# One ring of two tiles for all whole products of a recommender tower, and the direct sum moved up

## The chip, the core and the metric

The kernel runs on one core of a Trainium2 chip. The metric is the device time of one execution in microseconds (us); smaller is better. The core has five engines that run side by side and meet only at semaphores: TensorE (PE, matrix products; its weight loads are shown as PEld), VectorE (DVE), ScalarE (ACT), GpSimd (POOL) and SyncE (SP, which only issues transfers here). TensorE writes its sums to PSUM; everything else lies in SBUF.

## The reference

1024 samples; for each, one row of 32 numbers from each of 32 embedding tables. On these 32 x 32 values a compressed interaction network of three layers runs, then a small MLP. Cut to what matters:

```python
e = stack([tbl_f[ids[:, f]] for f in range(32)], axis=1)          # (1024, 32, 32) = x, dims (b, m, d)
z0 = relu(einsum('bhd,bmd,ohm->bod', x,  x, W0) + b0)             # 128 outputs: 64 go on as h1, 64 are "direct"
z1 = relu(einsum('bhd,bmd,ohm->bod', h1, x, W1) + b1)             # 128 outputs: 64 go on as h2, 64 are "direct"
z2 = relu(einsum('bhd,bmd,ohm->bod', h2, x, W2) + b2)             # 1 output
z  = concat(direct0, direct1, z2).sum(-1)                         # (1024, 129)
y  = relu(relu(concat(z, dense_ctx) @ W_top1 + b_top1) @ W_top2 + b_top2) @ W_top3
```

## The kernel before, in words

The 1024 x 32 columns (sample, d) are cut into 32 chunks of 1024 columns. For each chunk the rows x are gathered (8 indirect transfers, issued by POOL, line 371), stored to DRAM and read back in four rolled copies (`x_roll`, two slots). A layer's einsum is then: products of two rows, made elementwise by an engine, and a matmul of these product tiles with the weights. Product tiles are made two at a time, as 128 x 2048.

In layer 0 of a chunk two such pairs of tiles are "whole": fp32 products that TensorE multiplies as fp32 (`products0` on DVE, `layer0` on PE, k = 0 and 1). In layer 1, again two pairs are whole (`products1`, `layer1`), and six more, named A10, A12, A20, A22, A30, A32, are "split": DVE makes the product into `raw` (line 606), ACT rounds it to `prod_hi` (line 1009), and a subtraction makes the rest `prod_lo`; for A12, A22 and A30 DVE subtracts (`split_rest`, line 613), for A10, A20 and A32 POOL does (`lo`, line 384). TensorE then takes twelve 512-column matmuls for each split pair, four of each kind (hi x hi, lo x hi, hi x lo). One factor of the split products comes from PSUM: ACT copies the rolled h1 to `mlp_ps` (line 1026), and `products0` reads x from `mlp_ps` too (line 1032). `products1` reads `h_roll` and `x_roll`, both in SBUF. `sum_direct` (line 629) sums the direct outputs of the chunk before over d.

The order on each engine is written out by hand in its `step`; 4 chunks are written out, the loop body has 4 more, and 4 stand behind the loop. Engines are in-order. In step c, DVE makes layer 0 of chunk c + 1 and then layer 1 of chunk c; PE does `layer0(c+1, 0)`, the last split pair A32 of chunk c - 1, `layer0(c+1, 1)`, `layer1(c, 0)`, `layer1(c, 1)` and then A10 to A30 of chunk c.

Whole products are numbered: in step c they are `first0(c+1)`, `first0(c+1)+1` (layer 0) and then `first1(c)`, `first1(c)+1` (layer 1), four a chunk. `prod_ready` counts those made, `prod_used` those that PE has multiplied. Where they lie before the change:

```python
        pairs0 = prod[:, 0, :, :], raw[:, RAW_SLOT[A22], :, :]
        pairs1 = prod[:, 0, :, :], prod[:, 1, :, :]
```

So the second pair of layer 0 lies in a slot of `raw` which A22 also uses. The wait ahead of the second layer 1 product is `prod_used >= first1(c) - 2`, the use of the same slot one chunk earlier.

POOL's `lo` waits, besides for its data, for a semaphore named as its `window`, which sets beside which DVE instructions it runs. POOL's gathers for the chunk three ahead stand between its three subtractions: six, one, one.

Of the kernel before, what the change touches and what calls it, by code (L numbers as in the profile page):

```python
# [27 lines left out]
ALU = mybir.AluOpType  # L28
# [12 lines left out]
GATHERS = PART // DIM  # L41
# [37 lines left out]
    return c * (PAIRS0 + WHOLE1) + PAIRS0 + (0 if is_last(c) else PAIRS0)  # L79


def used_before(c, r):

    return SPLIT1 * c + (-1, 0, -3, -2, 1, 2)[r]
# [39 lines left out]
    return sum(LO_PER_CHUNK + (0 if pool_makes_last_lo(k) else LO_EXTRA) for k in range(c)) + LO_ORDER[r]  # L124

def build_tower(nc, gather_ids, row_base, table, w0, w0_swapped, w1_whole, w1_split, w2, b0, b1, b2,
                dense_t, wt1a, wt1b, bt1, wt2, bt2, wt3, out):  # L130
    with ExitStack() as ctx:
# [52 lines left out]
        top_a = sb("top_a", [P, BATCH])  # L184
        top_b = x_base

        x_base1 = raw[:, RAW_SLOT[A20], 0, :]

        pairs0 = prod[:, 0, :, :], raw[:, RAW_SLOT[A22], :, :]
        pairs1 = prod[:, 0, :, :], prod[:, 1, :, :]  # L190
        early = raw[:, 0:2, :, :].rearrange("p s k (t n) -> p (s k t) n", n=P)
        w0_swap, w16_raw, w16_swap, w16_rest = [
            early[:, 4 * k:4 * k + n, :] for k, n in enumerate((ROLLS, QUADS // 2, QUADS // 2, QUADS // 2))]
# [146 lines left out]
        def _(pool):  # L340
# [46 lines left out]
            def step(c, u, group):  # L387
                if is_last(c):
                    pool.wait_ge(x_copied, CHUNKS - 2)
                    nc.gpsimd.memset(top_b[:, :], 0.0).then_inc(top_b_zeroed, 1)  # L390
                if not_first(c) and pool_makes_last_lo(c - 1 if isinstance(c, int) else c):
                    lo(c - 1, A32, lo_ready, lo_count(c - 1, A30), lo32_ready)
                ahead = UNROLL - 1
                more = not isinstance(c, int) or c + ahead < CHUNKS
                after = c + ahead, (u + ahead) % UNROLL, group if u == 0 else group + 1
                if more:
                    gather(*after, range(0, 6))
                if not isinstance(c, int) or c + 2 < CHUNKS:
                    lo(c, A10, raw16_ready, c + 3, lo10_ready)
                else:  # L400
                    lo(c, A10, prod_ready, first1(c) + WHOLE1, lo10_ready)
                if more:
                    gather(*after, range(6, 7))
                if is_first(c):
                    lo(c, A20, lo_ready, lo_count(c, A12), lo20_ready)
                else:
                    lo(c, A20, direct_summed, c, lo20_ready)
                if more:
                    gather(*after, range(7, GATHERS))
                if u == 0 and (not isinstance(c, int) or c + UNROLL < CHUNKS):  # L410
# [108 lines left out]
        def _(dve):  # L519
# [14 lines left out]
            def twice(ap):  # L534
                return ap.unsqueeze(1).to_broadcast([P, PAIR, CHUNK])

            def whole(to, in0, in1):

                nc.vector.tensor_tensor(to, in0, in1, ALU.mult).then_inc(prod_ready, 1)  # L539

            def product16(c, u, group):

# [6 lines left out]
            def products0(c, u, group):  # L549
                s = u % 2  # L550

                copied = not_first(c, 2)
                base = mlp_ps[:, :] if copied else x_base[:, :] if is_first(c) else x_base1
                if copied:
                    dve.wait_ge(x_copied, c - 1)
                else:
                    dve.wait_ge(x_base_loaded, (c + 1) * 16)
                if is_first(c):

                    dve.wait_ge(x_roll_loaded[s][0], 16)  # L560
                    nc.vector.tensor_tensor(prod[:, 0, 0, :], x_base[:, :], x_roll[:, s, 0, :], ALU.mult
                                            ).then_inc(first_tile_ready, 1)
                    dve.wait_ge(x_roll_loaded[s][1], 16)
                    nc.vector.tensor_tensor(prod[:, 0, 1, :], x_base[:, :], x_roll[:, s, 1, :], ALU.mult
                                            ).then_inc(prod_ready, 1)
                for k in range(1 if is_first(c) else 0, PAIRS0):
                    for b in range(k * PAIR, (k + 1) * PAIR):
                        dve.wait_ge(x_roll_loaded[s][b], (c - s + 2) * 8)
                    if k == 0:
                        wait(dve, prod_used, first0(c) - 1)  # L570
                    elif not_first(c, 2):
                        dve.wait_ge(lo_ready, lo_count(c - 2, A22))
                    elif not_first(c):
                        dve.wait_ge(prod_used, PAIRS0)
                    whole(pairs0[k], twice(base), x_roll[:, s, k * PAIR:(k + 1) * PAIR, :])

            def split_rest16(c):

# [5 lines left out]
            def split_product(c, u, r):  # L584
# [8 lines left out]
                    dve.wait_ge(lo_ready, lo_count(c, A12))  # L593
                elif is_first(c):
                    dve.wait_ge(w1_ready, 1)
                    if r == A20:
                        dve.wait_ge(prod_ready, first0(c + 1) + PAIRS0)
                elif r == A12 and pool_makes_last_lo(c - 1 if isinstance(c, int) else c):
                    dve.wait_ge(lo32_ready, c)
# [55 lines left out]
            def step(c, u, group):  # L655
# [20 lines left out]
                split_rest(c, A22)  # L676
# [70 lines left out]
        def _(pe):  # L747
# [10 lines left out]
            def whole(ps, n, pair, weights, start=False, stop=False):  # L758
# [38 lines left out]

# [440 lines left out]
```

## Time and profile before

| | |
|---|---|
| median of 3 runs | 1119.52 us (1116.32 to 1120.87) |
| the profiled execution: its own time / span | 1119.52 us / 1117.7 us |
| PE busy | 1072.2 us, 3690 matmuls |
| DVE busy | 1057.7 us, 580 instructions |
| POOL busy | 900.2 us, 372 instructions |
| ACT busy | 722.5 us, 613 instructions |
| mean granted clock of TensorE | 0.992 |

The span runs from the first to the last instruction; the device time holds 1.8 us more around it. A row of the timeline gives start, duration, engine, line, operation, output and inputs, how many instructions are merged (x2), and in brackets for how long the engine stood idle before it and what ended that. Durations of DVE instructions in a row overlap by about 0.08 us, so the distance between two starts is what one costs. The ends of matmuls are modelled.

### The profile page before, as it was taken

How to read it: one execution, taken by the hardware profiler on the slowest of the kernel's cores; microseconds unless marked ns; L12 is line 12 of the kernel's file. 1: busy time of each engine (PE TensorE's matmuls, PEld its weight loads, DVE VectorE, ACT ScalarE, POOL GpSimd, SP SyncE). 2: the span in 40 equal slices, each digit the busy share in tenths (PEclk: the TensorE clock that was granted, in tenths of full speed). 3: DMA queues.
4: the chain of work that ended last, by engine and by line, in shares of the span. 5: the costliest groups of instructions: out<-in, count | busy, mean ns of one | idle time of the engine just before them, and what ended most of it. 6: DMA issues, size and time to landing. Idle time of an engine off the chain costs nothing.

```text
span 1117.7 us, 12296 instructions
## 1 busy us (share of the span) xinstructions
PE 1072.2 (96%) x3690; PEld 684.5 (61%) x3690; DVE 1057.7 (95%) x580; ACT 722.5 (65%) x613; POOL 900.2 (81%) x372
## 2 busy tenths in 40 slices
PE   3789999999999999999999999999999999999997
PEld 1356666666666666666666666666666666666665
DVE  1599999999999999999999999999999999999983
ACT  0267766666776666677666667766666776666765
POOL 6578998989899898989989898998889899854330
PEclk9889999999999999999999999999999999999999
DMA  6755444555544455545445555444555554444300
GB/s 189 209 174 168 131 144 136 161 179 154 169 135 143 135 158 178 170 151 138 142 137 155 177 172 150 141 139 139 155 175 174 149 150 129 145 147 137 97 1 0
DMA packets 73577, 162.98 MB, mean 146 GB/s; under 512 B 14785, under 2 KB 39874, under 8 KB 73554
## 3 DMA queue, kind: packets, MB, share of 16 engines
q1 hardware_dynamic: 53026, 148.09, 42.5%
q10 hardware_dynamic: 12336, 10.39, 2.9%
q0 software_dynamic: 8192, 4.21, 2.3%
q8 instruction: 11, 0.18, 0.1%
q14 instruction: 12, 0.10, 0.0%
HBM read 95.52 MB, written 8.39 MB: 93 GB/s over the span
## 4 chain that ended last, share of the span: by engine, by line
PE 26%; DVE 25%; issue 18%; DMA 10%; ACT 10%; POOL 4%; ACTq 4%; SPq 2%; POOLq 1%; DVEq 1%
PE z_ps L749 26%; DVE raw L606 10%; DVE prod L539 7%; DMA x_roll<-x_dram 5%; POOL prod_lo L384 4%; ACTq L1043 3%; ACT prod_hi L1009 3%; ACT mlp_ps L1026 3%; DMA gathered<-in_table,rows_sb 3%; DVE prod_lo L613 2%; DVE raw L539 2%; DVE top_a L629 2%; DMA x_dram<-gathered 1%; DMA x_part<-x_dram 1%; ACT h_roll L975 1%
## 5 line engine op out<-in xcount | busy, mean ns | idle before, releaser
L384 POOL TENSOR_TENSOR prod_lo<-raw,prod_hi 128x2048 fp32r<-128x2048 f32 x94 | 433.8, 4615 | 108.4 <-DVE prod_lo L613 29.5
L371 POOL DMA_INDIRECT gathered<-in_table,rows_sb x256 | 444.7, 1737 | 65.4 <-issue 59.4
L1009 ACT CAST prod_hi<-raw 128x2048 fp32r<-128x2048 f32 x192 | 366.7, 1910 | 130.0 <-DVE raw L606 116.2
L606 DVE TENSOR_TENSOR raw<-mlp_ps,x_roll 128x2048 f32<-128x2048 f32 x192 | 430.1, 2281 | 1.6 <-ACT mlp_ps L1026 1.5
L749 PE MATMUL z_ps<-prod,w_sb 128*128 128x512 f32 x768 | 343.2, 596 | 5.7 <-DVE prod L539 5.3
L749 PE MATMUL z_ps<-prod_hi,w_hi 128*128 128x512 f32 x776 | 265.6, 422 | 13.1 <-POOL prod_lo L384 12.8
L613 DVE TENSOR_TENSOR prod_lo<-raw,prod_hi 128x2048 fp32r<-128x2048 f32 x98 | 250.0, 2578 | 0.0
L749 PEld LDWEIGHTS z_ps<-prod,w_sb 128*128 128x128 f32 x768 | 146.5, 191 | 168.0 <-issue 160.8
L749 PE MATMUL z_ps<-prod_hi,w_lo 128*128 128x512 f32 x776 | 245.4, 396 | 0.0
L749 PE MATMUL z_ps<-prod_lo,w_hi 128*128 128x512 f32 x776 | 245.3, 396 | 0.0
L1026 ACT COPY mlp_ps<-h_roll 128x1024 f32<-128x1024 f32 x96 | 97.5, 1016 | 167.0 <-DVE raw L539 164.7
L749 PEld LDWEIGHTS z_ps<-prod_hi,w_hi 128*128 128x128 f32 x776 | 144.2, 189 | 71.3 <-POOL prod_lo L384 23.9
L749 PEld LDWEIGHTS z_ps<-prod_hi,w_lo 128*128 128x128 f32 x776 | 146.2, 188 | 35.6
L749 PEld LDWEIGHTS z_ps<-prod_lo,w_hi 128*128 128x128 f32 x776 | 146.3, 188 | 35.5
L539 DVE TENSOR_TENSOR prod<-h_roll,x_roll 128x2048 f32<-128x2048 f32 x64 | 143.6, 2285 | 0.2 <-PE z_ps L749 0.2
L749 PE MATMUL z_ps<-raw,w_sb 128*128 128x512 f32 x256 | 116.9, 600 | 2.7 <-DVE raw L539 2.7
L749 PEld LDWEIGHTS z_ps<-raw,w_sb 128*128 128x128 f32 x256 | 49.0, 192 | 53.9 <-issue 47.3
L975 ACT ACTIVATE h_roll<-z_ps,b_sb 64x1024 f32<-64x1024 f32 x64 | 71.1, 1110 | 9.1 <-PE z_ps L749 7.5
L539 DVE TENSOR_TENSOR raw<-mlp_ps,x_roll 128x2048 f32<-128x2048 f32 x30 | 68.5, 2282 | 1.1 <-DMA x_roll<-x_dram 1.0
L539 DVE TENSOR_TENSOR prod<-mlp_ps,x_roll 128x2048 f32<-128x2048 f32 x30 | 68.4, 2278 | 0.6 <-DMA x_roll<-x_dram 0.6
L992 ACT ACTIVATE h<-z_ps,b_sb 64x512 f32<-64x512 f32 x64 | 43.7, 683 | 22.4 <-PE z_ps L749 21.6
L982 ACT ACTIVATE direct<-z_ps,b_sb 64x1024 f32<-64x1024 f32 x32 | 35.7, 1116 | 6.9 <-DVE top_a L629 6.3
(75 smaller groups left out, 421.0 us busy)
## 6 DMA issues: line engine op xcount, KB each, us to landing
x_roll<-x_dram SPq DMA_DIRECT2D x128, 512.0 KB, 5.4
x_base<-x_dram SPq DMA_DIRECT2D x31, 512.0 KB
h_roll<-h_roll SPq DMA_DIRECT2D x32, 448.0 KB, 3.5
h_roll<-h_roll SPq DMA_DIRECT2D x32, 384.0 KB, 4.4
h_roll<-h_roll SPq DMA_DIRECT2D x32, 320.0 KB, 4.9
x_dram<-gathered SPq DMA_DIRECT2D x64, 128.0 KB, 1.7
twice<-raw ACTq DMA_DIRECT2D x128, 64.0 KB, 2.1
h_roll<-h_roll SPq DMA_DIRECT2D x32, 192.0 KB, 5.0
```

The source lines that it names most:

```text
L371: nc.gpsimd.indirect_dma_start(gathered[:, u, g * DIM:(g + 1) * DIM], None, table, bass.IndirectOffsetOnAxis(ap=rows_sb[:, col:col + 1], a ...
L384: nc.gpsimd.tensor_tensor(prod_lo[:, LO_SLOT[r], :, :], raw[:, RAW_SLOT[r], :, :], prod_hi[:, HI_SLOT[r], :, :], ALU.subtract).then_inc(re ...
L539: nc.vector.tensor_tensor(to, in0, in1, ALU.mult).then_inc(prod_ready, 1)
L606: nc.vector.tensor_tensor(raw[:, RAW_SLOT[r], :, :], twice(mlp_ps[:, :]), x_roll[:, s, k:k + PAIR, :], ALU.mult).then_inc(raw_ready, 1)
L613: nc.vector.tensor_tensor(prod_lo[:, LO_SLOT[r], :, :], raw[:, RAW_SLOT[r], :, :], prod_hi[:, HI_SLOT[r], :, :], ALU.subtract).then_inc(lo ...
L749: return nc.tensor.matmul(*args, **kw)
L975: nc.scalar.activation(h_roll[half * HID:(half + 1) * HID, 0, :], z0_ps[0:HID, :], ACT.Relu, bias=b0_sb[0:HID, :]).then_inc(h1_ready, 1)
L982: nc.scalar.activation(direct[0:HID, s, :], z0_ps[HID:P, :], ACT.Relu, bias=b0_sb[HID:P, :]).then_inc(direct0_ready, 1)
L992: nc.scalar.activation(h2[half * HID:(half + 1) * HID, :], z1_of(c)[0:HID, half * BANK:(half + 1) * BANK], ACT.Relu, bias=b1_sb[0:HID, :]) ...
L1009: nc.scalar.copy(prod_hi[:, HI_SLOT[r], :, :], raw[:, RAW_SLOT[r], :, :]).then_inc(hi_ready, 1)
L1026: nc.scalar.copy(mlp_ps[:, :], h_roll[:, a, :]).then_inc(roll_copied[a - 1], 1)
L1043: act.dma_start(twice16[copy * rows:(copy + 1) * rows, t * PART:(t + 1) * PART], raw16[t:P:2, :]).then_inc(twice16_ready, 16)
```

## The change

All whole products, of layer 0 and of layer 1, lie in the two slots of `prod`, taken in turn by their number, and product n waits until product n - 2 has been used. `raw` is left to the split products, and A22 loses its wait on `prod_used`. `sum_direct` moves from behind `split_rest(A12)` to right behind `products1`. On POOL the subtraction of A10 now waits for `direct_summed` (before: for `raw16_ready`), that of A20 for `lo_ready` of A12 (before: for `direct_summed`), and the gathers are split five, one, two.

```diff
-        pairs0 = prod[:, 0, :, :], raw[:, RAW_SLOT[A22], :, :]
-        pairs1 = prod[:, 0, :, :], prod[:, 1, :, :]
...
+def slot0(c, u):
+    return first0(c if isinstance(c, int) else u + UNROLL) % RING
+def slot1(c, u):
+    return first1(c if isinstance(c, int) else u + UNROLL) % RING
...
                 if more:
-                    gather(*after, range(0, 6))
-                if not isinstance(c, int) or c + 2 < CHUNKS:
-                    lo(c, A10, raw16_ready, c + 3, lo10_ready)
+                    gather(*after, range(0, 5))
+                if is_first(c):
+                    lo(c, A10, prod_ready, first1(c) + WHOLE1, lo10_ready)
                 else:
-                    lo(c, A10, prod_ready, first1(c) + WHOLE1, lo10_ready)
+                    lo(c, A10, direct_summed, c, lo10_ready)
                 if more:
-                    gather(*after, range(6, 7))
-                if is_first(c):
-                    lo(c, A20, lo_ready, lo_count(c, A12), lo20_ready)
-                else:
-                    lo(c, A20, direct_summed, c, lo20_ready)
+                    gather(*after, range(5, 6))
+                lo(c, A20, lo_ready, lo_count(c, A12), lo20_ready)
                 if more:
-                    gather(*after, range(7, GATHERS))
+                    gather(*after, range(6, GATHERS))
...
-            def whole(to, in0, in1):
-                nc.vector.tensor_tensor(to, in0, in1, ALU.mult).then_inc(prod_ready, 1)
+            def whole(n, slot, in0, in1):
+                wait(dve, prod_used, n - RING + 1)
+                nc.vector.tensor_tensor(prod[:, slot % RING, :, :], in0, in1, ALU.mult).then_inc(prod_ready, 1)
...
-                if r == A22 and not is_last(c):
-                    dve.wait_ge(prod_used, first0(c + 1) + PAIRS0)
...
-                    if k == 0:
-                        dve.wait_ge(prod_used, first1(c) - 1)
-                    elif not_first(c):
-                        dve.wait_ge(prod_used, first1(c) - 2 if not is_last(c) else first1(c))
-                    whole(pairs1[k], twice(h_roll[:, 0, :]),
+                    whole(first1(c) + k, slot1(c, u) + k, twice(h_roll[:, 0, :]),
...
                 if not_first(c):
                     products1(c, u)
+                    sum_direct(*later(c, u, group, -1))
                 if not isinstance(c, int) or c + 2 < CHUNKS:
                     product16(*later(c, u, group, 2))
                 split_product(c, u, A20)
                 split_product(c, u, A22)
                 split_rest(c, A12)
-                if not_first(c):
-                    sum_direct(*later(c, u, group, -1))
```

What stands on DVE in step 3 before, from the first product of layer 1 to A30 (`h_roll` products are `products1`, `raw16` is `product16`, `top_a` is `sum_direct`):

```order
L539 TENSOR_TENSOR prod<-h_roll,x_roll 128x2048 [waits prod_used,h1_ready]
L539 TENSOR_TENSOR prod<-h_roll,x_roll 128x2048 [waits prod_used]
L546 TENSOR_TENSOR raw16<-gathered,x_part16 128x256 [waits twice16_ready,x_part16_loaded,gather_done0]
L606 TENSOR_TENSOR raw<-mlp_ps,x_roll 128x2048 [waits lo20_ready,roll_copied2]
L606 TENSOR_TENSOR raw<-mlp_ps,x_roll 128x2048 [waits prod_used,lo_ready,roll_copied2]
L613 TENSOR_TENSOR prod_lo<-raw,prod_hi 128x2048 [waits split_used,hi_ready]
L629 TENSOR_REDUCE top_a<-direct 128x4x8 [waits direct1_ready,direct0_ready]
L606 TENSOR_TENSOR raw<-mlp_ps,x_roll 128x2048 [waits lo10_ready,roll_copied3]
```

and the same place after it:

```order
L545 TENSOR_TENSOR prod<-h_roll,x_roll 128x2048 [waits prod_used,h1_ready]
L545 TENSOR_TENSOR prod<-h_roll,x_roll 128x2048 [waits prod_used]
L627 TENSOR_REDUCE top_a<-direct 128x4x8 [waits direct1_ready,direct0_ready]
L552 TENSOR_TENSOR raw16<-gathered,x_part16 128x256 [waits twice16_ready,x_part16_loaded,gather_done0]
L604 TENSOR_TENSOR raw<-mlp_ps,x_roll 128x2048 [waits lo20_ready,roll_copied2]
L604 TENSOR_TENSOR raw<-mlp_ps,x_roll 128x2048 [waits lo_ready,roll_copied2]
L611 TENSOR_TENSOR prod_lo<-raw,prod_hi 128x2048 [waits split_used,hi_ready]
L604 TENSOR_TENSOR raw<-mlp_ps,x_roll 128x2048 [waits lo10_ready,roll_copied3]
```

The sum has moved over four instructions; the second product keeps a wait on `prod_used`, with another value (`first1(c)` in place of `first1(c) - 2`).

On POOL, step 28 before (the last chunk that still gathers), from the subtraction of A32 of chunk 27 on:

```order
L384 TENSOR_TENSOR prod_lo<-raw,prod_hi 128x2048 [waits lo_ready,split_used,hi_ready]
L371 DMA gathered<-in_table,rows_sb 128x32 [waits late_copied,rows_made,ids_loaded]
L371 DMA gathered<-in_table,rows_sb 128x32 x5
L384 TENSOR_TENSOR prod_lo<-raw,prod_hi 128x2048 [waits raw16_ready,split_used,hi_ready]
L371 DMA gathered<-in_table,rows_sb 128x32 [waits late_copied,rows_made,ids_loaded]
L384 TENSOR_TENSOR prod_lo<-raw,prod_hi 128x2048 [waits direct_summed,split_used,hi_ready]
L371 DMA gathered<-in_table,rows_sb 128x32 [waits late_copied,rows_made,ids_loaded]
```

and after it:

```order
L392 TENSOR_TENSOR prod_lo<-raw,prod_hi 128x2048 [waits lo_ready,split_used,hi_ready]
L379 DMA gathered<-in_table,rows_sb 128x32 [waits late_copied,rows_made,ids_loaded]
L379 DMA gathered<-in_table,rows_sb 128x32 x4
L392 TENSOR_TENSOR prod_lo<-raw,prod_hi 128x2048 [waits direct_summed,split_used,hi_ready]
L379 DMA gathered<-in_table,rows_sb 128x32 [waits late_copied,rows_made,ids_loaded]
L392 TENSOR_TENSOR prod_lo<-raw,prod_hi 128x2048 [waits lo_ready,split_used,hi_ready]
L379 DMA gathered<-in_table,rows_sb 128x32 [waits late_copied,rows_made,ids_loaded]
L379 DMA gathered<-in_table,rows_sb 128x32
```

One gather has moved from ahead of A10's subtraction to behind A20's, and both subtractions wait for another DVE instruction.

## Rows read from the trace of the kernel before

**Rows 1.** The page, busy time: us, share of the span, instructions.

```profile
PE 1072.2 (96%) x3690; PEld 684.5 (61%) x3690; DVE 1057.7 (95%) x580; ACT 722.5 (65%) x613; POOL 900.2 (81%) x372
```

**Rows 2.** The waits: engine, line, releaser: us in total, times, longest.

```profile
PE z_ps L749 <- POOL prod_lo L384: 12.8, 24, 3.4
```

**Rows 3.** Timeline of DVE, one chunk: start us, us, instruction, xcount.

```profile
498.24 2.28 DVE L613 TENSOR_TENSOR prod_lo<-raw,prod_hi 128x2048 fp32r<-128x2048 f32 x1
...
533.24 2.27 DVE L539 TENSOR_TENSOR prod<-mlp_ps,x_roll 128x2048 f32<-128x2048 f32 x1
...
537.79 0.69 DVE L581 TENSOR_TENSOR hi_lo<-twice,hi_lo 64x512 fp32r<-64x512 f32 x1
...
538.93 4.49 DVE L606 TENSOR_TENSOR raw<-mlp_ps,x_roll 128x2048 f32<-128x2048 f32 x2
543.34 4.49 DVE L539 TENSOR_TENSOR prod<-h_roll,x_roll 128x2048 f32<-128x2048 f32 x2
547.74 0.42 DVE L546 TENSOR_TENSOR raw<-gathered,x_part 128x256 f32<-128x256 f32 x1
548.07 4.48 DVE L606 TENSOR_TENSOR raw<-mlp_ps,x_roll 128x2048 f32<-128x2048 f32 x2
552.47 2.92 DVE L613 TENSOR_TENSOR prod_lo<-raw,prod_hi 128x2048 fp32r<-128x2048 f32 x1
555.31 1.21 DVE L629 TENSOR_REDUCE top_a<-direct 128x1024 f32 x1
556.44 4.47 DVE L606 TENSOR_TENSOR raw<-mlp_ps,x_roll 128x2048 f32<-128x2048 f32 x2
560.84 4.85 DVE L613 TENSOR_TENSOR prod_lo<-raw,prod_hi 128x2048 fp32r<-128x2048 f32 x2
```

**Rows 4.** Timeline of PE, the same chunk and the end of the one before.

```profile
528.69 0.74 PE L749 MATMUL z_ps<-prod_hi,w_hi 128*128 128x512 f32 x2 [0.21 <-POOL prod_lo L384]
...
543.43 3.60 PE L749 MATMUL z_ps<-raw,w_sb 128*128 128x512 f32 x8
546.47 1.03 PE L749 MATMUL z_ps<-hi_lo,w_sb 128*128 128x512 f32 x2
...
554.87 0.82 PE L749 MATMUL z_ps<-prod_hi,w_hi 128*128 128x512 f32 x2
...
561.39 0.73 PE L749 MATMUL z_ps<-prod_hi,w_hi 128*128 128x512 f32 x2 [0.58 <-POOL prod_lo L384]
```

**Rows 5.** Timeline of POOL, the same stretch.

```profile
528.79 2.83 POOL L371 DMA_INDIRECT gathered<-in_table,rows_sb  x1 [0.15 <-issue]
...
539.62 0.95 POOL L371 DMA_INDIRECT gathered<-in_table,rows_sb  x1 [0.30 <-issue]
...
548.66 4.57 POOL L384 TENSOR_TENSOR prod_lo<-raw,prod_hi 128x2048 fp32r<-128x2048 f32 x1
553.39 2.83 POOL L371 DMA_INDIRECT gathered<-in_table,rows_sb  x1 [0.16 <-issue]
556.69 4.65 POOL L384 TENSOR_TENSOR prod_lo<-raw,prod_hi 128x2048 fp32r<-128x2048 f32 x1 [0.47 <-DVE top_a L629]
```

**Rows 6.** Timeline of PE: two idle stretches, early and late.

```profile
65.43 0.80 PE L749 MATMUL z_ps<-prod_hi,w_hi 128*128 128x512 f32 x1 [3.42 <-POOL prod_lo L384]
...
1062.06 7.10 PE L749 MATMUL z_ps<-prod,w_sb 128*128 128x512 f32 x16 [1.86 <-DVE prod L539]
```

**Rows 7.** Windows: stretch, length, busy of PE, PEld, DVE, ACT, POOL, granted clock, DMA share, GB/s.

```profile
66.00:68.00 2.00, 2.00 (x6) 1.59 (x5) 2.00 (x1) 2.00 (x2) 0.49 (x1) 0.50 0.67 174
...
70.00:72.00 2.00, 2.00 (x8) 1.59 (x7) 2.00 (x2) 1.95 (x3) 2.00 (x1) 0.76 1.01 248
...
1064.00:1070.00 6.00, 6.00 (x18) 3.03 (x17) 6.00 (x4) 5.04 (x4) 4.57 (x1) 1.00 0.00 0
```

**Rows 8.** Timeline of DVE: layer 1 products of chunk 1 and of chunk 30.

```profile
88.19 4.48 DVE L539 TENSOR_TENSOR prod<-h_roll,x_roll 128x2048 f32<-128x2048 f32 x2
...
1030.77 4.49 DVE L539 TENSOR_TENSOR prod<-h_roll,x_roll 128x2048 f32<-128x2048 f32 x2
```

More of the change, by code:

```diff
@@ L124, in lo_count @@
     return sum(LO_PER_CHUNK + (0 if pool_makes_last_lo(k) else LO_EXTRA) for k in range(c)) + LO_ORDER[r]
+assert UNROLL % RING == 0
 def build_tower(nc, gather_ids, row_base, table, w0, w0_swapped, w1_whole, w1_split, w2, b0, b1, b2,
@@ L185, in build_tower @@
         top_b = x_base
-        x_base1 = raw[:, RAW_SLOT[A20], 0, :]
-        pairs0 = prod[:, 0, :, :], raw[:, RAW_SLOT[A22], :, :]
-        pairs1 = prod[:, 0, :, :], prod[:, 1, :, :]
+        x_base1 = raw[:, RAW_SLOT[A22], 0, :]
         early = raw[:, 0:2, :, :].rearrange("p s k (t n) -> p (s k t) n", n=P)
@@ L568, in products0 @@
                         dve.wait_ge(x_roll_loaded[s][b], (c - s + 2) * 8)
-                    if k == 0:
-                        wait(dve, prod_used, first0(c) - 1)
-                    elif not_first(c, 2):
-                        dve.wait_ge(lo_ready, lo_count(c - 2, A22))
-                    elif not_first(c):
-                        dve.wait_ge(prod_used, PAIRS0)
-                    whole(pairs0[k], twice(base), x_roll[:, s, k * PAIR:(k + 1) * PAIR, :])
+                    whole(first0(c) + k, slot0(c, u) + k, twice(base), x_roll[:, s, k * PAIR:(k + 1) * PAIR, :])
             def split_rest16(c):
@@ L595, in split_product @@
                     dve.wait_ge(w1_ready, 1)
-                    if r == A20:
+                    if r == A22:
                         dve.wait_ge(prod_ready, first0(c + 1) + PAIRS0)
@@ L643, in products1 @@
                 for k in range(PAIRS0):
-                    if k == 0:
-                        dve.wait_ge(prod_used, first1(c) - 1)
-                    elif not_first(c):
-                        dve.wait_ge(prod_used, first1(c) - 2 if not is_last(c) else first1(c))
-                    whole(pairs1[k], twice(h_roll[:, 0, :]),
+                    whole(first1(c) + k, slot1(c, u) + k, twice(h_roll[:, 0, :]),
                           x_roll[:, u % 2, k * PAIR:(k + 1) * PAIR, :])
@@ L756, in over_banks, with whole @@
                 return last
-            def whole(ps, n, pair, weights, start=False, stop=False):
+            def whole(ps, n, slot, weights, start=False, stop=False):
                 first = isinstance(n, int) and n == 0
                 pe.wait_ge(first_tile_ready if first else prod_ready, 1 if first else n + 1)
-                over_banks(ps, weights[:, 0, :], pair[:, 0, :], start=start)
+                over_banks(ps, weights[:, 0, :], prod[:, slot % RING, 0, :], start=start)
                 if first:
                     pe.wait_ge(prod_ready, 1)
-                return over_banks(ps, weights[:, 1, :], pair[:, 1, :], stop=stop).then_inc(prod_used, 1)
+                return over_banks(ps, weights[:, 1, :], prod[:, slot % RING, 1, :], stop=stop).then_inc(prod_used, 1)
             def split(ps, c, r, stop=False):
@@ L789, in layer0 @@
                     wait(pe, direct0_ready, c)
-                whole(z0_ps, first0(c) + k, pairs0[k], w0_sb[:, k * PAIR:(k + 1) * PAIR, :], start=k == 0)
+                whole(z0_ps, first0(c) + k, slot0(c, u) + k, w0_sb[:, k * PAIR:(k + 1) * PAIR, :], start=k == 0)
             def layer1(c, u, k):
-                whole(z1_of(c), first1(c) + k, pairs1[k], w1_sb[:, k * PAIR:(k + 1) * PAIR, :], start=k == 0)
+                whole(z1_of(c), first1(c) + k, slot1(c, u) + k, w1_sb[:, k * PAIR:(k + 1) * PAIR, :], start=k == 0)
             def layer0_pairs16(c):
```

## The prediction

> **What bounds the kernel now.** I read the page's busy times first, then the waits, then the timelines of DVE, PE and POOL over one chunk. DVE and PE are both nearly full [rows 1]; the reader is to see that neither can take a new wait for nothing. The one regular wait of PE is for a subtraction of POOL [rows 2], 0.2 to 0.6 us a chunk, at A20 [rows 4]. The second of a pair of layer 1 products starts at 1030.77 + 2.20 in chunk 30 and at 88.19 + 2.20 in chunk 1 [rows 8]: 942.6 us over 29 chunks, 32.5 us a chunk.
>
> What sets PE's phase against DVE is a chain: DVE's subtraction of A12 ends, the direct sum follows, at its end POOL begins A20's subtraction (556.69), and this ends at 561.34; PE starts A20 0.05 us later [rows 3 to 5]. From there PE has no gap: from A20's start at 528.69 it reaches the end of `layer0(c+1, 1)` at 543.43 + 3.60 = 547.03, 18.34 us later [rows 4].
>
> **The ring.** The four whole products of a step are 4c+2, 4c+3 (layer 0) and 4c+4, 4c+5 (layer 1). With two slots, 4c+2 and 4c+3 wait for uses long past, and 4c+4 waits for 4c+2, as before: PE multiplies the whole pair A32 between 4c+2 and 4c+3, and starts 4c+3 at 543.43, so 4c+2 was used well ahead of 543.34. The last, 4c+5, now waits for 4c+3, where before it waited for the use of one chunk earlier. In the trace it starts at 543.34 + 2.20 = 545.54, but PE ends 4c+3 at 547.03 [rows 3, 4]. So DVE is held 1.5 us in every step from 0 to 30 unless PE comes earlier; queued behind it are the direct sum, `product16`, A20, A22 and the subtraction of A12, for which A20's subtraction on POOL, and then PE, wait. That closes a loop, since PE's A20 sets the next 547.03. A stall of 1.5 us is thus not the price; the length of the loop is.
>
> Its length, with t = 0 at the start of product 4c+5, released by PE:
> - product 4c+5, 2.20 (half of 547.74 - 543.34); direct sum, 1.13 (556.44 - 555.31); `product16`, 0.33; A20 and A22, 4.40 (552.47 - 548.07) [rows 3]: t = 8.06.
> - The subtraction of A12. It takes 2.28 undisturbed, but 2.92 at 552.47, where POOL's A10 subtraction runs on until 548.66 + 4.57 = 553.23 [rows 3, 5]: 0.76 us of overlap cost 0.64. Now POOL starts A10 when the direct sum ends, held by `product16` until 3.75, and ends at about 8.3, so the overlap is 0.24 and the cost 0.1: 2.38, t = 10.44.
> - The gather between A10 and A20. A gather takes 0.95 when DVE reads PSUM (539.62), 2.83 when it meets a subtraction: the one at 553.39 ends at 556.22, 0.83 after the subtraction's end at 552.47 + 2.92 = 555.39 [rows 3, 5]. Before, the direct sum hid it. Now A20's subtraction is opened at 10.44 but the gather ends at 11.27: t = 11.30.
> - A20's subtraction, 4.65, and 0.05 to PE [rows 4, 5]: t = 16.0.
> - PE to the end of product 4c+3 of the next step, 18.34, and about 0.04 to DVE (estimate, from the 0.05 between POOL and PE): t = 34.4.
>
> 34.4 against 32.5: 1.9 us a chunk. Moving the direct sum shortens nothing in this loop, as it stands in it before and after.
>
> The Trainium skill, SBUF — State Buffer, section "SBUF: two separate sides", says that the port pair of DVE and GpSimd is an exclusive lock held for a whole instruction, and that a DVE instruction with two SBUF inputs takes it only against a GpSimd instruction that reads SBUF. The subtractions in the trace agree (0.76 of overlap cost 0.64). Taken narrowly, a gather, which writes descriptors, would not be held; the trace differs, 2.83 against 0.95. By the rule the gather would leave A20's subtraction to start at 10.44 + 0.17 and the loop would be 33.7 us, 1156 us in all; I go by the trace.
>
> **DVE's own length**, for the work beside the loop. A30 and A32 end at about 14.8; POOL's A20 subtraction ends at 15.95, where before it overlapped the next DVE subtraction by 0.5 (561.34 against 560.84) and cost some 0.35 [rows 3, 5]; now the overlap is 1.2 and the cost 1.05. The two subtractions end at 20.3. POOL has two gathers there, each ending 0.83 after a DVE subtraction as the one at 528.79 does, so its A32 subtraction starts at 21.2 and not 20.5, and the small `hi_lo` subtraction of DVE (0.69 free [rows 3]) meets it for 1.2 us and takes 1.7. Layer 0's products, A10, A12 and the first layer 1 product follow, and DVE stands ready for 4c+5 at 33.4. So it waits about 1.0 us there, and all that is behind these collisions is covered; without the ring's wait they alone would make a chunk 33.4 us. The bounds of the ring's price per chunk are 0 (DVE ends as late as PE does) and 1.9; I take 1.9, as every term of it is a row.
>
> PE waits in turn: it has done A12 at 560.81 - 547.03 = 13.8, and gets A20 at 16.0, so 2.2 us idle, of which 0.5 falls ahead of A10, which it reaches at 554.87 - 547.03 = 7.84 while POOL ends it at 8.3 [rows 4].
>
> The dropped wait of A22 gives nothing: product 4c+3 had been used at 547.03, 3.2 us before A22 starts at 550.27 [rows 3, 4]. The new place of `x_base1` acts in chunk 1 alone. ACT has its input for A30 at about 9.2, ahead of 10.4. The transfers are not moved, apart from one gather, which has three chunks until it is needed.
>
> **Sum**, against the profiled execution, whose own time, 1119.5, is the median of the runs. Before chunk 1: its product waits the same 1.5 us, and chunk 0 gives 0.5 (its wait is hidden in part by POOL's late first subtraction): +2.0. Chunks 1 to 29: 28 loops at +1.9, +53, and one without gathers at 33.7, +1.2. Behind chunk 30 there is no further layer 0 product, and DVE's order is as long as before: 0. Together +56: 1176 us, 5.0% slower.
>
> **Rivals.**
> 1. Only the collisions count: PE arrives earlier than the modelled ends of matmuls say, and DVE's own 33.4 us is the bound. 28 x 0.9 + 2 = +27: 1147. For it: the ends are modelled. Against it: the last part of `layer0` is issued at 546.47 at the latest, still 0.9 after 545.54, so it must save more than the ends' 0.56.
> 2. TensorE's clock falls in the new idle time. After 3.42 us of idle, until 65.43, it ran at a granted 0.50, the lower level (1.2 GHz), and had 0.76 in 70 to 72, so that the low level lasted about 5.3 us; after 1.86 us it stayed at 1.00 (2.4 GHz) [rows 6, 7]. I expect 1.7 and 0.5 in one chunk, nearer the second. If it fell each time, PE would lose about 2.6 us (half of 5.3) right behind A20, in the loop: 28 x 2.6 = +73: 1249. In a few chunks, 1180 to 1200.
> 3. `product16` is late for once (it waits for three transfers) and POOL's A10 subtraction, opened by the sum, goes first: DVE is held 4.6 us, 39 us a chunk, about 1305. Against it: it now starts 0.08 after the instruction ahead of it, without a wait [rows 3].
> 4. Not slower: A20's subtraction is opened by DVE's own subtraction instead of the sum behind it, so PE's 0.6 us of waiting goes, PE moves ahead of DVE and product 4c+5 finds its slot free; DVE saves the 0.5 at A12's subtraction, 32.0 us a chunk: -15, 1105. It decides at one point: in the loop A20's subtraction would have to start by 9.4 us, and its data-side opening comes at 10.4. That A12's subtraction stands behind the sum either way speaks against it.
>
> That the change doesn't do what it says I exclude: the wait is in the order of instructions, with the value given above.
>
> **Chances.** Forecast 0.75, rival 1 0.10, rival 2 0.07, rival 3 0.02, rival 4 0.04, the rest spread. The range takes in the loop of 33.7 and of 34.9 (half a microsecond lost at a collision), and rival 1: 1145 to 1200. Taking 0.5% as what a measurement can tell from no change: faster 0.03, within 0.02, slower 0.95.
>
> **What would show it.** Right: DVE idle ahead of the second layer 1 product for about 1 us in each chunk, released by PE; the starts of these products 34.4 us apart; PE idle ahead of A20 for about 1.7 us, released by POOL, and 0.5 ahead of A10; A12's subtraction near 2.4 us, the first one of the next pair near 3.3, `hi_lo` near 1.7. Wrong: no idle time there (rival 1 or 4), a granted clock under 1 in the loop (rival 2), a `product16` of 4 us or more (rival 3), or a gather between A10 and A20 that doesn't last until after the subtraction.

## The result, and the profile after

The changed kernel takes 1176.6 us (median of 4 runs, 1175.0 to 1177.8) against 1119.7 us before: a ratio of 1.051 (95% interval 1.049 to 1.054), 57 us slower. The forecast was 1176 us. Its profiled execution took 1174.36 us, with a span of 1172.6 us.

The busy times of the changed kernel:

```profile
PE 1082.9 (92%) x3690; PEld 683.0 (58%) x3690; DVE 1085.5 (93%) x580; ACT 721.5 (62%) x613; POOL 884.4 (75%) x372
```

Against [rows 1] both full engines have lost share: PE 96 to 92%, DVE 95 to 93%. DVE is also busy for 28 us more with the same 580 instructions: instructions that collide with one of POOL take longer in the rows (the small `hi_lo` subtraction 1.42 us below, 0.69 in [rows 3]).

The waits of the changed kernel (total us, times, longest):

```profile
PE z_ps L742 <- POOL prod_lo L392: 53.2, 32, 3.9
DVE prod L545 <- PE z_ps L742: 31.6, 32, 2.5
```

Line 545 is line 539 of before; each of 32 products waited 1.0 us there on average. PE's wait for POOL was 12.8 us [rows 2]. So PE waits for POOL, and DVE waits for PE: the two waits of one loop. DVE over one chunk, one round from the second layer 1 product to the next:

```profile
539.14 2.29 DVE L545 TENSOR_TENSOR prod<-h_roll,x_roll 128x2048 f32<-128x2048 f32 x1 [0.98 <-PE z_ps L742]
541.35 1.21 DVE L627 TENSOR_REDUCE top_a<-direct 128x1024 f32 x1
542.48 0.41 DVE L552 TENSOR_TENSOR raw<-gathered,x_part 128x256 f32<-128x256 f32 x1
542.81 4.48 DVE L604 TENSOR_TENSOR raw<-mlp_ps,x_roll 128x2048 f32<-128x2048 f32 x2
547.21 2.28 DVE L611 TENSOR_TENSOR prod_lo<-raw,prod_hi 128x2048 fp32r<-128x2048 f32 x1
...
553.81 5.51 DVE L611 TENSOR_TENSOR prod_lo<-raw,prod_hi 128x2048 fp32r<-128x2048 f32 x2
...
564.07 1.42 DVE L581 TENSOR_TENSOR hi_lo<-twice,hi_lo 64x512 fp32r<-64x512 f32 x1
...
573.39 2.29 DVE L545 TENSOR_TENSOR prod<-h_roll,x_roll 128x2048 f32<-128x2048 f32 x1 [0.86 <-PE z_ps L742]
```

The same round on POOL:

```profile
542.74 4.57 POOL L392 TENSOR_TENSOR prod_lo<-raw,prod_hi 128x2048 fp32r<-128x2048 f32 x1 [3.76 <-DVE top_a L627]
547.46 2.87 POOL L379 DMA_INDIRECT gathered<-in_table,rows_sb  x1
550.35 4.61 POOL L392 TENSOR_TENSOR prod_lo<-raw,prod_hi 128x2048 fp32r<-128x2048 f32 x1
```

and on PE, the end of the `layer0` before, A10, and then from A20 to the end of the next `layer0(c+1, 1)`:

```profile
535.51 3.60 PE L742 MATMUL z_ps<-prod,w_sb 128*128 128x512 f32 x8
...
547.37 0.73 PE L742 MATMUL z_ps<-prod_hi,w_hi 128*128 128x512 f32 x2
...
555.01 0.74 PE L742 MATMUL z_ps<-prod_hi,w_hi 128*128 128x512 f32 x2 [1.77 <-POOL prod_lo L392]
...
569.76 3.60 PE L742 MATMUL z_ps<-prod,w_sb 128*128 128x512 f32 x8
```

A reader can walk round it: product at 539.14, sum, `product16`, A20 and A22, subtraction of A12 until 549.49; the gather at 547.46 ends at 550.33, 0.84 later; A20's subtraction ends at 554.96; PE starts A20 at 555.01 and ends `layer0` at 573.36; the next product starts at 573.39. 34.25 us, against 32.5 before. From chunk 1 (94.10) to chunk 30 the distance is

```profile
94.10 2.29 DVE L545 TENSOR_TENSOR prod<-h_roll,x_roll 128x2048 f32<-128x2048 f32 x1 [1.20 <-PE z_ps L742]
...
1054.28 2.29 DVE L545 TENSOR_TENSOR prod<-h_roll,x_roll 128x2048 f32<-128x2048 f32 x1 [1.00 <-PE z_ps L742]
...
1087.85 2.29 DVE L545 TENSOR_TENSOR prod<-h_roll,x_roll 128x2048 f32<-128x2048 f32 x1 [1.67 <-PE z_ps L742]
```

993.75 us, where it was 942.6 [rows 8]: 51.2 of the 54.9 us by which the span grew. The rest, 3.7 us, lies ahead of chunk 1. Behind chunk 30 nothing changed: 84.75 us to the end, 84.7 before. The rounds from chunk 1 to chunk 29 are alike, 34.22 to 34.25 us, but for one of 35.79 us, in which TensorE's clock fell (rival 2, below).

### The profile page after: what moved, and what is told of

Read it like the earlier page. It is cut to its first block, busy times and chain, and to the rows that moved or that the text cites. A ratio compares the mean times of both kernels' runs of the same rounds, so it can differ in the third digit from the quotient of the medians.

```text
span 1172.6 us, 12278 instructions
## 1 busy us (share of the span) xinstructions
PE 1082.9 (92%) x3690; PEld 683.0 (58%) x3690; DVE 1085.5 (93%) x580; ACT 721.5 (62%) x613; POOL 884.4 (75%) x372
## 4 chain that ended last, share of the span: by engine, by line
PE 41%; issue 18%; POOL 17%; DVE 12%; ACT 9%; DMA 2%; POOLq 1%; DVEq 1%; ACTq 0%; SPq 0%
PE z_ps L742 41%; POOL prod_lo L392 12%; POOL gathered L379 5%; DVE raw L604 5%; ACT prod_hi L1002 4%; DVE top_a L627 3%; DVE prod L545 2%; ACT mlp_ps L1019 2%; ACT direct L989 1%; DVE prod_lo L611 1%; ACT h L985 1%; DMA x_roll<-x_dram 1%; DMA gathered<-in_table,rows_sb 1%; DVE hi_lo L581 0%; POOLq L311 0%
## 5 line engine op out<-in xcount | busy, mean ns | idle before, releaser
L742 PE MATMUL z_ps<-prod,w_sb 128*128 128x512 f32 x1024 | 460.2, 598 | 7.6 <-DVE prod L545 7.6
L604 DVE TENSOR_TENSOR raw<-mlp_ps,x_roll 128x2048 f32<-128x2048 f32 x192 | 429.9, 2280 | 0.1
L742 PEld LDWEIGHTS z_ps<-prod,w_sb 128*128 128x128 f32 x1024 | 195.7, 191 | 221.1 <-issue 207.8
L742 PEld LDWEIGHTS z_ps<-prod_hi,w_hi 128*128 128x128 f32 x776 | 141.5, 189 | 127.2 <-POOL prod_lo L392 78.5
L545 DVE TENSOR_TENSOR prod<-h_roll,x_roll 128x2048 f32<-128x2048 f32 x64 | 146.2, 2286 | 31.6 <-PE z_ps L742 31.6
L545 DVE TENSOR_TENSOR prod<-mlp_ps,x_roll 128x2048 f32<-128x2048 f32 x60 | 134.4, 2276 | 0.6 <-issue 0.6
L581 DVE TENSOR_TENSOR hi_lo<-twice,hi_lo 64x512 fp32r<-64x512 f32 x32 | 47.8, 1495 | 1.2 <-ACT hi_lo L1043 0.2
L627 DVE TENSOR_REDUCE top_a<-direct 128x1024 f32 (+1 forms) x32 | 38.7, 1211 | 0.0
L1043 ACT CAST hi_lo<-twice 128x512 fp32r<-128x512 f32 x32 | 19.6, 614 | 26.7 <-DMA twice<-raw 26.7
```

What stands on the lines that cost most here:

```text
L545: nc.vector.tensor_tensor(prod[:, slot % RING, :, :], in0, in1, ALU.mult).then_inc(prod_ready, 1)
L581: nc.vector.tensor_tensor(hi_lo16[rows, :], twice16[rows, :], hi_lo16[rows, :], ALU.subtract).then_inc(lo16_ready, 1)
L627: nc.vector.tensor_reduce(sums[:, :, bass.ds(group * rows, rows)], direct[:, u % 2, :].rearrange("p (q r d) -> p q r d", q=QUADS, d=DIM), ...
L742: return nc.tensor.matmul(*args, **kw)
```

## The experiments

Ratios are to the kernel before, run beside each kernel on the same chip. A chunk is the distance between the starts of two such products, the median of the 28 distances from chunk 1 to chunk 29 of the trace.

| kernel | ratio (95%) | a chunk, us |
|---|---|---|
| changed kernel | 1.051 (1.049 to 1.054) | 34.24 |
| the wait alone | 1.037 (1.035 to 1.039) | 33.85 |
| all but the ring | 1.020 (1.018 to 1.022) | 33.20 |
| gathers six, none, two | 1.034 (1.032 to 1.035) | 33.57 |
| gathers six, one, one | 1.052 (1.049 to 1.054) | 34.24 |
| sum and product16 between the products | 1.045 (1.043 to 1.046) | 33.93 |
| product16 alone between them | 1.053 (1.051 to 1.055) | 34.19 |
| sum back behind A12's subtraction | 1.026 (1.023 to 1.028) | 33.42 |
| chunk 0's window restored | 1.049 (1.046 to 1.052) | 34.24 |
| before, with A20's new window alone | 0.992 (0.990 to 0.994) | 32.19 |
| before, for comparison | 1 | 32.49 |

**The wait alone.** To the kernel before:

```diff
-                    elif not_first(c):
-                        dve.wait_ge(prod_used, first1(c) - 2 if not is_last(c) else first1(c))
+                    else:
+                        dve.wait_ge(prod_used, first1(c))
```

> The kernel before with one number changed: the second layer 1 product waits for prod_used >= first1(c), the value the ring gives it, in place of first1(c) - 2. Slots, order of instructions and POOL are as before. Theory (the loop): a chunk lasts as long as the loop from this product by way of A20's subtraction on POOL and PE's layer 0 back to it: 2.20 + 0.33 + 4.40 + 2.84 + 1.13 + 0.17 + 4.65 + 0.05 + 18.34 + 0.04 = 34.15 us, so 1119.7 + 29 x 1.65 + 1.5 = about 1169 us, with DVE idle about 1.6 us ahead of the product in each chunk. Rival a (a wait is paid once and PE then runs ahead): about 1121 us. Rival b (the POOL side of the change makes the loss, not the wait): 1120 us.

Measured: 1.037, 41.8 us, with DVE idle ahead of the product:

```profile
528.86 2.29 DVE L539 TENSOR_TENSOR prod<-h_roll,x_roll 128x2048 f32<-128x2048 f32 x1 [1.63 <-PE z_ps L749]
...
535.80 2.56 DVE L613 TENSOR_TENSOR prod_lo<-raw,prod_hi 128x2048 fp32r<-128x2048 f32 x1
...
562.70 2.29 DVE L539 TENSOR_TENSOR prod<-h_roll,x_roll 128x2048 f32<-128x2048 f32 x1 [1.39 <-PE z_ps L749]
```

One number in one wait makes nearly three quarters of the loss, and it is paid again in each chunk, which excludes both rivals. The expectation was 0.3 us a chunk too long: the gather ahead of A10's subtraction no longer delays it, so A12's subtraction took 2.56 and not 2.92 us.

**All but the ring.** The changed kernel with `pairs0` and `pairs1` and their waits as before; the sum, POOL's windows and the gathers as changed.

> The changed kernel without the ring: whole products lie and wait as in the kernel before, but the direct sum stands behind products1, POOL's windows are the new ones and the gathers are split five, one, two. Theory: no wait for the ring, and DVE's own length with its collisions with POOL is left, 34.25 - 0.98 = 33.3 us a chunk: 1120 + 29 x 0.8 = about 1143 us. Rival b (the POOL side makes the whole loss): 1176 us. Rival c (the collisions cost nothing without the ring): 1120 us.

Measured: 1.020, 23.6 us; expected 23. No product waits for PE here, and DVE has no idle time in these rows:

```profile
569.80 5.52 DVE L611 TENSOR_TENSOR prod_lo<-raw,prod_hi 128x2048 fp32r<-128x2048 f32 x2
...
579.75 1.58 DVE L579 TENSOR_TENSOR hi_lo<-twice,hi_lo 64x512 fp32r<-64x512 f32 x1
...
586.10 4.48 DVE L537 TENSOR_TENSOR prod<-h_roll,x_roll 128x2048 f32<-128x2048 f32 x2
```

The pair of subtractions takes 5.52 us (4.85 in [rows 3]) and `hi_lo` 1.58 (0.69 there); chunks are 33.2 and 33.3 us in turn. This is DVE's own length with its collisions. The two parts cost 41.8 and 23.6 us alone and 57 together, less than their sum: of two constraints on one chunk the longer one is paid, 34.25 against 33.2. Together they also lengthen the loop itself, from 33.85 us with the wait alone: the sum still stands ahead of A20's subtraction, but no longer hides the gather (from the start of the second product to that of A20's subtraction 550.35 - 539.14 = 11.21 us, against 10.80 with the wait alone).

**No gather ahead of A20's subtraction.** To the changed kernel:

```diff
-                    gather(*after, range(0, 5))
+                    gather(*after, range(0, 6))
...
-                if more:
-                    gather(*after, range(5, 6))
```

> The changed kernel with the gathers split six, none, two: no gather stands between the subtractions of A10 and A20 on POOL. Theory: A20's subtraction starts 0.17 us after DVE's subtraction of A12 and not 0.86 after, the loop is 0.7 us shorter, 33.55 us, and since DVE's own length falls too (its A22 subtraction meets POOL for 0.5 instead of 1.2 us) the loop still sets the time: 1176.6 - 29 x 0.7 = about 1156 us. Rival (the gather is not in the path, as the port's rule for instructions that read SBUF would have it): 1176 us.

Measured: 1.034; against the changed kernel's 1.051 that is 0.018 x 1116 = 20 us less, and the chunk 0.67 us shorter, both as expected. The gather lies in the path. A20's subtraction now starts at 0.17 us behind A12's (570.59 + 2.28 = 572.87):

```profile
570.59 2.28 DVE L609 TENSOR_TENSOR prod_lo<-raw,prod_hi 128x2048 fp32r<-128x2048 f32 x1
```

```profile
573.04 4.64 POOL L392 TENSOR_TENSOR prod_lo<-raw,prod_hi 128x2048 fp32r<-128x2048 f32 x1 [2.36 <-DVE prod_lo L609]
```

(The first fence is DVE's timeline, the second POOL's, both of this kernel.)

**Gathers six, one, one.** The changed kernel with `range(0, 6)`, `range(6, 7)` and `range(7, GATHERS)`.

> The changed kernel with the gathers split six, one, one as in the kernel before: one gather fewer stands behind A20's subtraction, so POOL's A32 subtraction starts about 0.7 us sooner and DVE's hi_lo subtraction should fall from 1.6 back to about 0.9 us. Theory (the loop sets the time): this shortens only DVE's own length, which has 1 us to spare; the loop holds the gather between A10 and A20 still, so no change: a ratio to the kernel before near 1.051. DVE's idle time ahead of the second layer 1 product grows from 0.9 to about 1.6 us. Rival (the collisions behind A20 are part of the loss): 0.7 us a chunk less, ratio 1.033.

Measured: 1.052, the same as the changed kernel. DVE's own length fell (`hi_lo` 0.69 and 0.93 in the two chunks looked at), and all of it turned into idle time:

```profile
536.91 2.29 DVE L545 TENSOR_TENSOR prod<-h_roll,x_roll 128x2048 f32<-128x2048 f32 x1 [1.65 <-PE z_ps L742]
...
571.16 2.29 DVE L545 TENSOR_TENSOR prod<-h_roll,x_roll 128x2048 f32<-128x2048 f32 x1 [1.42 <-PE z_ps L742]
```

The chunk is 34.25 us here and 34.24 in the median, as in the changed kernel. The collisions behind A20 are covered in the changed kernel.

**The sum and product16 between the two products.** To the changed kernel:

```diff
-                    products1(c, u)
+                    products1(c, u, range(0, 1))
                     sum_direct(*later(c, u, group, -1))
...
                     product16(*later(c, u, group, 2))
+                if not_first(c):
+                    products1(c, u, range(1, PAIRS0))
```

with A10's window `prod_ready` for all chunks.

> The changed kernel with the direct sum and product16 (1.46 us of DVE) between the two layer 1 products, and A10's subtraction on POOL opened by the second product instead of the sum. Theory: the loop starts at the second product, so these 1.46 us leave it; it becomes about 32.8 to 33.1 us, the ring's wait goes, and DVE's own 33.3 to 33.6 us is the bound: about 1150 to 1156 us. Rival (the length of a chunk is PE's, which waits for POOL, and the place of the sum ahead of A20 is the same to it): 1176 us.

Measured: 1.045. The rival's 1176 us is excluded too, but the gain was 7 us and not 20 to 26. DVE:

```profile
563.18 4.48 DVE L601 TENSOR_TENSOR raw<-mlp_ps,x_roll 128x2048 f32<-128x2048 f32 x2
567.57 2.28 DVE L542 TENSOR_TENSOR prod<-h_roll,x_roll 128x2048 f32<-128x2048 f32 x1
570.25 1.22 DVE L624 TENSOR_REDUCE top_a<-direct 128x1024 f32 x1 [0.39 <-ACT direct L988]
...
571.72 2.29 DVE L542 TENSOR_TENSOR prod<-h_roll,x_roll 128x2048 f32<-128x2048 f32 x1
...
578.32 2.56 DVE L608 TENSOR_TENSOR prod_lo<-raw,prod_hi 128x2048 fp32r<-128x2048 f32 x1
```

and ACT:

```profile
565.57 1.92 ACT L1001 CAST prod_hi<-raw 128x2048 fp32r<-128x2048 f32 x1 [3.15 <-DVE raw L601]
567.51 1.39 ACT L984 ACTIVATE h<-z_ps,b_sb 64x512 f32<-64x512 f32 x2
568.92 1.11 ACT L988 ACTIVATE direct<-z_ps,b_sb 64x1024 f32<-64x1024 f32 x1
```

and the last matmuls of A32 on PE:

```profile
566.60 0.62 PE L741 MATMUL z_ps<-prod_hi,w_lo 128*128 128x512 f32 x2
```

The wait for the slot has gone, and a wait of 0.3 to 0.4 us for the direct outputs stands in its place. ACT's order puts the cast of A10's product and the h outputs ahead of them. In these rows PE's A32 had ended at 567.22, and the cast, which began when DVE had made the product, ended at 567.49: the sum waits for DVE's own work of a moment before, by way of ACT. DVE has no other idle time in a chunk, so the loop through POOL and PE no longer sets the time, and DVE does. Its own length is 33.2 to 33.3 us without the ring; here come 0.3 to 0.4 for this wait and 0.3 for A12's subtraction, which takes 2.56 us in place of 2.28, as in the next run. That gives the 33.8 to 34.1 us found; I had expected 33.3 to 33.6. I had checked the slot and not the sum's own input.

**product16 alone between them.** As above, but the sum behind the second product again and A10's window `direct_summed`.

> The changed kernel with product16 alone (0.33 us) between the two layer 1 products; the direct sum stays behind the second, and opens A10's subtraction. In the run with the sum between them too, the sum waited 0.3 to 0.4 us for the direct outputs that ACT makes after PE's A32, and a chunk fell only from 34.25 to 34.08 us. Theory: that wait was what stopped it; without the sum there, product16's 0.33 us leave the loop and nothing takes their place: 33.9 us a chunk, ratio 1.051 - 29 x 0.33 / 1117 = 1.043, better than with 1.46 us moved (1.045), and no wait ahead of the sum. Rival (parting the two products costs something by itself): 1.045 or more.

Measured: 1.053, no gain; my expectation missed, and the time lies where the rival had it. There is no wait ahead of the sum, so that part held. But:

```profile
539.55 2.29 DVE L545 TENSOR_TENSOR prod<-h_roll,x_roll 128x2048 f32<-128x2048 f32 x1 [0.68 <-PE z_ps L744]
541.76 1.21 DVE L627 TENSOR_REDUCE top_a<-direct 128x1024 f32 x1
542.89 4.48 DVE L604 TENSOR_TENSOR raw<-mlp_ps,x_roll 128x2048 f32<-128x2048 f32 x2
547.28 2.56 DVE L611 TENSOR_TENSOR prod_lo<-raw,prod_hi 128x2048 fp32r<-128x2048 f32 x1
```

```profile
543.14 4.56 POOL L392 TENSOR_TENSOR prod_lo<-raw,prod_hi 128x2048 fp32r<-128x2048 f32 x1 [3.79 <-DVE top_a L627]
```

(DVE, then POOL.) `product16` stood between the opening of A10's subtraction and A20's product; without it POOL ends 0.42 us into A12's subtraction (543.14 + 4.56 = 547.70 against 547.28), and that takes 2.56 instead of 2.28 us. Of the 0.33 us that left the loop 0.28 came back: 34.19 us a chunk. So what parting the products cost is this collision. It takes 0.3 us in the run before too, so my theory that the wait for the direct outputs alone had stopped that run was only half of it.

**The sum back behind A12's subtraction.** To the changed kernel:

```diff
                     products1(c, u)
-                    sum_direct(*later(c, u, group, -1))
...
                 split_rest(c, A12)
+                if not_first(c):
+                    sum_direct(*later(c, u, group, -1))
```

with A10's window `raw16_ready` as before.

> The changed kernel with the direct sum back behind DVE's subtraction of A12 and A10's subtraction on POOL opened by raw16_ready again; the ring, A20's window (lo_ready of A12) and the gathers five, one, two stay. The sum leaves the path from the second layer 1 product to A20's subtraction. Theory: loop = 2.20 + 0.33 + 4.40 + 2.5 + 0.85 + 4.61 + 0.05 + 18.33 + 0.04 = 33.3 us against 34.25: ratio 1.051 - 29 x 0.95 / 1117 = about 1.026. Rival (as where the sum stood between the products, ratio 1.045: another wait of the same length takes its place, here by way of the direct outputs of ACT): 1.045 to 1.051.

Measured: 1.026 and 33.42 us a chunk (1.026 and 33.3 expected). With the ring in place, moving the sum up (with A10's window) costs 0.026 x 1116 = 29 us: it stands then in the loop, and behind A12's subtraction it doesn't, once A20's window is `lo_ready`. Some 3 of these 29 us are not the sum's: the edit also gives chunk 0 its old window back, and that is worth 3.4 us by itself (next run).

**Chunk 0's window.** The changed kernel with `lo(0, A10, raw16_ready, 3, ...)`.

> The changed kernel with A10's subtraction on POOL in chunk 0 opened by raw16_ready, as before the change, in place of prod_ready. In the trace of the changed kernel product16 of step 0 took 4.69 us, since POOL's subtraction had begun 0.1 us before it. Theory: it takes 0.42 us again, and the second layer 1 product of chunk 1 starts at about 92.5 us and not 94.1: 1.5 us in all. Rival: POOL's subtraction is as late anyway (it waits for ACT's rounding), and the start of chunk 1 doesn't move.

In the changed kernel, DVE and then POOL, chunk 0:

```profile
52.86 2.29 DVE L545 TENSOR_TENSOR prod<-h_roll,x_roll 128x2048 f32<-128x2048 f32 x1 [1.07 <-PE z_ps L742]
...
59.59 4.69 DVE L552 TENSOR_TENSOR raw<-gathered,x_part 128x256 f32<-128x256 f32 x1
```

```profile
59.49 4.50 POOL L392 TENSOR_TENSOR prod_lo<-raw,prod_hi 128x2048 fp32r<-128x2048 f32 x1 [13.55 <-ACT prod_hi L1002]
```

With the window restored:

```profile
57.64 0.42 DVE L552 TENSOR_TENSOR raw<-gathered,x_part 128x256 f32<-128x256 f32 x1
...
88.79 2.29 DVE L545 TENSOR_TENSOR prod<-h_roll,x_roll 128x2048 f32<-128x2048 f32 x1 [0.77 <-PE z_ps L742]
```

`product16` takes 0.42 us again. From the second product of chunk 0 (50.91 here) to that of chunk 1 are 37.9 us against 94.10 - 52.86 = 41.2: 3.4 us less, where 1.5 was expected. Other traces agree: with the new window in chunk 0 this distance is 41.2 us in both runs that change only the gathers, and with the old one 37.85 in the run before this. The time, 1.049, agrees with a gain of 2 us but can't tell it from none; the rows can.

**A20's new window alone, in the kernel before.**

```diff
-                if is_first(c):
-                    lo(c, A20, lo_ready, lo_count(c, A12), lo20_ready)
-                else:
-                    lo(c, A20, direct_summed, c, lo20_ready)
+                lo(c, A20, lo_ready, lo_count(c, A12), lo20_ready)
```

> The kernel before with one thing of the change: A20's subtraction on POOL opened by lo_ready of A12 in place of direct_summed. Slots, waits, the place of the sum and the gathers are as before. The sum (1.13 us) then runs beside the gather that ends 0.83 us after the subtraction of A12. Theory: A20's subtraction starts 0.45 us sooner, PE's wait of 0.2 to 0.6 us ahead of A20 goes, and DVE's A22 subtraction no longer meets POOL (0.35 us less): a chunk falls from 32.5 to about 32.2 us, where PE's own 32.1 us stops it: ratio 0.992. Rival (another wait takes its place): 1.000.

Measured: 1107.3 us against 1116.1, a ratio of 0.992 (0.990 to 0.994): 0.8% less than the kernel before, a small gain but clear of noise. The median chunk is 32.19 us against 32.49 (single ones vary from 31.8 to 32.6, but for one of 34.0 at the start), where 32.2 was expected.

```profile
547.64 2.56 DVE L610 TENSOR_TENSOR prod_lo<-raw,prod_hi 128x2048 fp32r<-128x2048 f32 x1
550.13 1.21 DVE L626 TENSOR_REDUCE top_a<-direct 128x1024 f32 x1
...
555.65 4.48 DVE L610 TENSOR_TENSOR prod_lo<-raw,prod_hi 128x2048 fp32r<-128x2048 f32 x2
```

```profile
548.21 2.83 POOL L371 DMA_INDIRECT gathered<-in_table,rows_sb  x1 [0.15 <-issue]
551.06 4.65 POOL L384 TENSOR_TENSOR prod_lo<-raw,prod_hi 128x2048 fp32r<-128x2048 f32 x1
```

```profile
200.00:500.00 300.00, 299.70 (x1054) 193.63 (x1053) 295.93 (x160) 203.49 (x170) 258.46 (x107) 1.00 0.51 157
```

(DVE, POOL, and a window with columns as in [rows 7].) The gather ends at 551.04 beside the sum; A20's subtraction ends at 555.71, 0.06 us into the next DVE subtraction, and the pair takes 4.48 us in place of 4.85 [rows 3]. PE is now busy for 299.7 of 300 us and sets the time.

## Why the prediction was right, and where it was not

- **The ring closes a loop.** Right: idle of about 1.0 us ahead of the second product, released by PE, was forecast, and it is 0.8 to 1.0 in the rows shown; the wait alone makes 1.037.
- **The loop's length, 34.4.** It is 34.25. The one term that was off is A12's subtraction: 2.28 and not 2.38. POOL began A10 at 3.60 us, not held until 3.75, and ends at 547.31, 0.1 us into A12's subtraction, which cost nothing. The gather was 0.84 behind it (0.83), POOL 4.61 (4.65), PE 18.35 (18.34). The last loop, without gathers, was 1087.85 - 1054.28 = 33.57 (33.7). Together 993.75 us from chunk 1 to chunk 30, where the sum had 996.9, and 1.55 of the 993.75 are the fall of the clock (rival 2).
- **The total is in part luck.** The rounds were forecast at +54 us and measured at +51.2, 1.55 of it from the clock, which had no part in the sum; the start was forecast at +2.0 and is +3.7. The errors offset each other: +56 against the 54.9 by which the span grew, and 1176 against 1176.6. The mechanism and each round hold to 0.2 us, the nearness of the total doesn't show more.
- **DVE's own length, 33.4, covered.** The run without the ring had 33.2 and 33.3, and with a shorter own length nothing was gained. The subtraction pair took 5.51 (forecast 3.3 for its first, so 5.5), `hi_lo` 1.42 and 1.60 (1.7).
- **PE idle ahead of A20 of 1.7 us and ahead of A10 of 0.5.** Ahead of A20 it is 1.77 us in three chunks of four and 1.33 in the fourth. A10 starts 547.37 - (535.51 + 3.60) = 8.26 us after the end of `layer0`, against 7.84 before, so 0.4 later.
- **The start, +2.0.** Wrong: 94.10 against 88.19 + 2.20 is 3.7 us. The term left out `product16` in chunk 0, held by POOL for 4.3 us. That was my rival 3, dismissed since `product16` "starts 0.08 after the instruction ahead of it", which is so from chunk 1 on. In chunk 0 the change opens A10's subtraction by `prod_ready`, long fulfilled, and ACT's rounding alone decided. It is worth 3.4 us by the rows, once; so the rest of the forecast for the start was too much.
- **The gather and the port.** The Trainium skill, SBUF — State Buffer, section "SBUF: two separate sides", taken narrowly, would have let the gather through, for 1156 us. The measurement decides: 1176.6 with the gather between the subtractions, and 20 us less without it there, so it is held, and counts.
- **Rival 1** (the ends of matmuls are modelled): product 573.39 starts 0.03 after the modelled end 573.36, so the ends can be used.
- **Rival 2** (the clock) came true in one round. Behind the idle time at A20 of the chunk shown it stayed at 1.00; five chunks later, behind 1.79 us of idle time until 726.23, it fell to 0.50 (1.2 GHz), and the next second product came 35.79 us after the one before (746.15 - 710.36). Two windows of PE, with the columns of [rows 7], then the wait on PE and the product on DVE:

```profile
555.00:560.00 5.00, 4.99 (x21) 4.05 (x22) 5.00 (x4) 2.60 (x3) 4.58 (x2) 1.00 0.82 314
...
728.00:731.00 3.00, 3.00 (x8) 2.35 (x8) 3.00 (x3) 0.82 (x2) 2.69 (x2) 0.50 0.81 319
```

```profile
726.23 0.73 PE L742 MATMUL z_ps<-prod_hi,w_hi 128*128 128x512 f32 x2 [1.79 <-POOL prod_lo L392]
```

```profile
746.15 2.29 DVE L545 TENSOR_TENSOR prod<-h_roll,x_roll 128x2048 f32<-128x2048 f32 x1 [2.53 <-PE z_ps L742]
```

That is 1.55 us once, where the rival had 2.6 in each chunk. Behind the other 27 waits of 1.33 to 1.80 us it didn't fall. The traces with gathers six, one, one, with the sum between, and with `product16` between have one such round each, that with chunk 0's window two, and those with the wait alone (waits up to 1.72 us) and without the gather (up to 1.5) none. What picks the round isn't shown. "In a few chunks, 1180 to 1200" was too much for what a fall costs.
- **Rival 4** (not slower): A20's earlier window does help, alone (0.992) and with the slot's wait in place (33.42 us a chunk with the sum back, 33.85 with the wait alone, though these two also differ in the slots and in how the gathers are split), but only while the sum stands behind A12's subtraction and hides the gather. The argument against it, that "A12's subtraction stands behind the sum either way", is misread: before, the sum stands behind the subtraction [rows 3]. Likewise "moving the direct sum shortens nothing" is true of the change as it is, but left where it was the sum would have been out of the loop, 0.8 us a chunk.

## What to carry to other kernels

Before buffers are merged into a ring, compare for each product in the trace when it starts and when the reader of its new slot ends; if the reader is late, the price isn't the gap but what the full round is longer than the chunk was: from the held instruction through everything that its delay pushes, back to the reader. Work moved inside that round costs at each iteration, even if it costs nothing in total; work outside is covered. When an instruction is moved, check its own input too, and what it used to keep apart.

## What the runs showed of the hardware

- A small DVE instruction with two SBUF inputs that starts 0.10 us behind a POOL subtraction waits for its end: 4.69 us in place of 0.42.
- DVE's reduction holds no gather up: the gather at 548.21 ran on through its time and ended 0.84 us behind the subtraction ahead (550.20), as it does when a product from PSUM follows.
- TensorE's clock can fall after waits much shorter than the 3.42 us of [rows 6, 7], and rarely does: behind 28 waits of 1.33 to 1.80 us, one in each chunk of 34 us, the granted clock stayed at 1.00 (2.4 GHz) 27 times and fell once, behind 1.79 us, to 0.50 (1.2 GHz) for a little over 3 us. That round was 1.55 us longer.
